# State-space products of an 8-core fusion block divided between VectorE and GpSimd

**Profile.** The page is one execution under the profiler, slowest core; times in us unless marked ns, Lnnn a source line. Parts: engine busy times, 40 slices in busy tenths (PEclk is TensorE's granted clock), DMA queues, the critical chain, the costliest instruction groups (busy, mean ns, idle before and its releaser), DMA issues.

```text
span 255.7 us, 4557 instructions; the slowest of 8 cores (251.9 to 255.7 us)
## 1 busy us (share of the span) xinstructions
PE 178.7 (70%) x1689; PEld 137.2 (54%) x1689; DVE 176.7 (69%) x424; ACT 128.6 (50%) x191; POOL 88.5 (35%) x90
## 2 busy tenths in 40 slices
PE   0000000333279998899889998896999999999993
PEld 0000000332259575344333633496998999999993
DVE  2999999999979889999998395425765431322321
ACT  5200089700255964576677778742345754444440
POOL 5000000000099951655551011033554454444441
PEclk9999999999999999999999999999799999999999
DMA  3999400000003508000000000016213022331101
GB/s 93 243 338 339 151 0 0 3 3 3 3 1 145 224 4 338 35 2 4 3 6 2 4 0 0 1 31 212 75 62 112 14 106 85 123 122 65 63 0 62
DMA packets 8181, 19.65 MB, mean 77 GB/s; under 512 B 1152, under 2 KB 4960, under 8 KB 7776
## 3 DMA queue, kind: packets, MB, share of 16 engines
q1 hardware_dynamic: 7648, 18.81, 21.6%
q10 hardware_dynamic: 512, 0.56, 1.0%
HBM read 13.72 MB, written 0.84 MB: 57 GB/s over the span
## 4 chain that ended last, share of the span: by engine, by line
PE 51%; DVE 9%; ACT 4%; DMA 3%; POOL 2%; issue 2%; DVEq 0%; ACTq 0%
PE ring L1055 8%; PE ring L999 7%; PE ring L1000 7%; PE ring L1001 6%; PE av_ps L1072 5%; ACT probs L715 3%; PE side L999 3%; DVE m_neg L876 3%; PE side L1000 3%; PE side L1001 3%; DMA gates<-gate_dram 2%; PE av_ps L1000 2%; PE av_ps L1001 2%; PE av_ps L999 2%; DMA gate_dram<-gate_t 1%
## 5 line engine op out<-in xcount | busy, mean ns | idle before, releaser
L945 POOL TENSOR_TENSOR act_l<-gated,act_h 128x384 fp32r<-128x384 f32 x36 | 36.9, 1027 | 55.1 <-ACT act_h L668 55.0
L764 DVE TENSOR_TENSOR gated<-gated,gates 128x384 f32<-128x384 f32 x32 | 19.7, 618 | 40.6 <-ACT gated L657 35.1
L497 PE MATMUL kps<-ZR,GR 128*32 128x32 f32 x256 | 7.3, 242 | 57.8 <-DVE mark L468 57.8
L876 DVE TENSOR_REDUCE m_neg<-ring 128x2 f32<-128x768 f32 x48 | 44.3, 952 | 3.5 <-PE ring L1055 2.5
L715 ACT ACTIVATE probs<-ring 128x768 f32<-128x768 f32 x48 | 37.9, 809 | 15.0 <-PE ring L1055 11.1
L497 PEld LDWEIGHTS kps<-ZR,GR 128*32 128x32 f32 x256 | 6.8, 155 | 58.2 <-issue 48.1
L1055 PE MATMUL ring<-QK 64*128 64x384 f32 x192 | 33.9, 408 | 4.5 <-ACT probs L715 2.5
L999 PE MATMUL ring<-dn_h,act_h 128*128 128x256 f32 x108 | 31.1, 288 | 2.1 <-POOL act_l L945 2.1
L1055 PEld LDWEIGHTS ring<-QK 64*128 64x128 f32 x192 | 16.3, 184 | 28.6 <-issue 12.7
L668 ACT ACTIVATE act_h<-gated 128x384 fp32r<-128x384 f32 x36 | 18.8, 523 | 25.3 <-DVE gated L764 24.0
L1000 PE MATMUL ring<-dn_l,act_h 128*128 128x256 f32 x108 | 30.8, 285 | 0.0
(11 more groups left out here) (209 smaller groups left out, 445.1 us busy)
## 6 DMA issues: line engine op xcount, KB each, us to landing
gates<-gate_dram SPq DMA_DIRECT2D x16, 384.0 KB, 3.5
up_raw<-in_w_up SPq DMA_DIRECT2D x1, 2304.0 KB, 17.9
dn_raw<-in_w_down SPq DMA_DIRECT2D x1, 2304.0 KB, 23.7
QK<-qk_h SPq DMA_DIRECT2D x8, 192.0 KB, 2.4
QK<-qk_h SPq DMA_DIRECT2D x4, 384.0 KB, 2.7
QK<-qk_l SPq DMA_DIRECT2D x8, 192.0 KB, 2.4
ws_raw<-in_w_small SPq DMA_DIRECT2D x1, 1040.0 KB, 11.3
out<-h SPq DMA_DIRECT2D x2, 384.0 KB, 2.5
```

The costliest lines, as they stand in the source:

```text
L764: dve.tensor_tensor(gated[:, u % 3, :], gated[:, u % 3, :], gates[at % GATE_RING][:, q % 2, :], ALU.mult) \
L876: read(dve.tensor_reduce(m_neg[b][:, n // NT // PART, n % NT, :, n // NT % PART], psum(what, n, b).rearrange("p (e n) -> p e n", e=2)[:, : ...
L945: pool.tensor_tensor(act_l[:, u % 3, :], gated[:, u % 3, :], act_h[:, u % 3, :].bitcast(f32), ALU.subtract).then_inc(lo_done, 1)
```

**Starting point.**

| what | before |
|---|---|
| time, median of 3 runs | 258.38 us |
| time of the profiled execution | 257.45 us |
| its span on the slowest core (core 3) | 255.7 us |
| busy: TensorE / VectorE / ScalarE / GpSimd | 178.7 / 176.7 / 128.6 / 88.5 us |
| VectorE busy, 25 to 60 us | 34.31 of 35 us |
| GpSimd busy, 25 to 60 us | 0.56 of 35 us |
| TensorE busy, 25 to 60 us / 60 to 66 us | 4.72 / 3.02 us |
| TensorE on kps, first 40 channels | 48.1 to about 50.4 us |
| landing of up_raw / dn_raw, after their issue | 17.9 / 23.7 us |
| TensorE's granted clock, 0 to 150 us | 1.00 |
| gated<-gated,gates on VectorE, 128x384, both operands in SBUF, mean | 618 ns |
| xT_l<-side,xT_h on VectorE, 128x384, one operand in PSUM | 0.56 us |
| idle time of VectorE before xT_l, for ScalarE's xT_h | 1.16 us |

**Task.**

```python
# tokens of the image: a state-space kernel, 256 channels x 64 states x 256 positions
dtA = (-exp(inv_A_real) + 1j * A_imag) * exp(log_dt)[:, None]
dA = (1 + dtA / 2) / (1 - dtA / 2)
V = exp(log(dA)[:, :, None] * arange(256))
h = 2 * einsum('chn,hnl->chl', C * B, V).real          # per batch entry, [256, 256]
h = concatenate([h, txt], axis=1)                      # 384 tokens of 256
h = h + attention(layernorm(h))                        # 16 heads, position code, own layernorm
h = h + mixture_of_experts(layernorm(h))               # 2 shared, 16 routed, 4 chosen
```

**Patch.** The channels of G are divided. GpSimd makes G for channels 84 to 127, all operands in SBUF. VectorE makes it for channels 0 to 83, with copies of the steps and the base in PSUM (held) and its cross products in PSUM (cross). GpSimd starts when the last step is there. The powers are made in another order, by squares to the 8th and products for 3, 5 to 7 and 9 to 15, with the scalar factors between them; ScalarE places powers 0 to 8 early and 9 to 15 later. The first products of the position code's angles go to ScalarE, the low part of the query and key weights goes from before the transposes to after the first norm. TensorE takes Z as the stationary side and G as the moving one, so that image is laid out by batch entry and token.

```diff
-CHUNK_SIZE = (40, 40, 32, 16)
-CHUNK_FROM = (0, 40, 80, 112)
+OWN = 84
+DVE_CHUNKS = ((0, 24), (24, 36), (60, 24))
+POOL_CHUNKS = ((84, 28), (112, 16))
+PE_CHUNKS = (
+    (0, "DVE", DVE_CHUNKS[0]),
+    (0, "POOL", POOL_CHUNKS[0]),
+    (1, "DVE", DVE_CHUNKS[1]),
+    (2, "DVE", DVE_CHUNKS[2]),
+    (1, "POOL", POOL_CHUNKS[1]),
+)
...
+            held = ps("held", [P, 2, BANK], tok)
+            cross = ps("cross", [P, 3 * BANK], tok)
...
+            held_steps = [part[:, 0:(LEVELS + 1) * OWN].rearrange("p (l j) -> p l j", j=OWN)
+                          for part in (held[:, 0], held[:, 1])]
+            held_base = [part[:, (LEVELS + 1) * OWN:(LEVELS + 2) * OWN] for part in (held[:, 0], held[:, 1])]
+            held_eighth = [kps[:, 2 * BANK - P:2 * BANK], cross[:, 2 * BANK:2 * BANK + P]]
...
+                    def place(lo, hi):
+
+                        for z, v, sign in ((ZR, VR, 1.0), (ZI, VI, -1.0)):
+                            for half in range(HALVES):
+                                rows_h = slice(half * NST, (half + 1) * NST)
+                                act.activation(z[rows_h, :, half, lo:hi], v[rows_h, :, lo:hi], ACT.Copy, scale=sign) \
+                                    .then_inc(powers_placed, 1)
...
+                    act.wait_ge(zeros_set, 2)
+                    act.wait_ge(powers_low, 1)
+                    place(0, POW // 2 + 1)
+                    act.wait_ge(scal_ready, 1)
+                    act.wait_ge(cst_in, 32)
+                    act.activation(turns[:, :, 0, :], frq[:, :, :], ACT.Identity, scale=scal[:, C_FREQ:C_FREQ + 1])
+                    act.activation(turns[:, :, 1, :], frq[:, :, :], ACT.Identity, scale=scal[:, C_FREQ:C_FREQ + 1],
+                                   bias=quarter[:, :]).then_inc(angle, 1)
...
+                    place(POW // 2 + 1, POW)
...
-                    def times(o, a, m):
-
-                        turn = len(free_at) % 2
-                        x, y = room(X[:, turn], o[0]), room(Y[:, turn], o[1])
-                        dve.wait_ge(dve_step, count[0])
+                    def after(nth):
+                        dve.wait_ge(dve_step, nth)
+
+                    def products(o, a, m, x, y):
+
                         counted(dve.tensor_tensor(o[0], a[0], m[0], ALU.mult))
-                        cross_x = counted(dve.tensor_tensor(x, a[1], m[1], ALU.mult))
+                        counted(dve.tensor_tensor(x, a[1], m[1], ALU.mult))
                         counted(dve.tensor_tensor(o[1], a[0], m[1], ALU.mult))
-                        cross_y = counted(dve.tensor_tensor(y, a[1], m[0], ALU.mult))
-                        dve.wait_ge(dve_step, cross_x)
+                        return counted(dve.tensor_tensor(y, a[1], m[0], ALU.mult))
+
+                    def sums(o, x, y):
+
                         counted(dve.tensor_tensor(o[0], o[0], x, ALU.subtract))
-                        dve.wait_ge(dve_step, cross_y)
-                        free_at.append(counted(dve.tensor_tensor(o[1], o[1], y, ALU.add)))
...
+                    def own_times(o, a, m):
+
+                        x, y = (room(cross[:, n * 3 * BANK // 2:(n + 1) * 3 * BANK // 2], part) for n, part in enumerate(o))
+                        after(count[0])
+                        after(products(o, a, m, x, y))
+                        sums(o, x, y)
...
-                    squared(power(2), power(1))
-                    by_power(2, 2)
-                    by_power(4, 4)
...
+                    crossed = square_products(power(2), power(1), aside(0))
+                    at_root.append(first_factors())
+                    after(crossed)
+                    z2 = square_difference(power(2), aside(0))
+                    after(z2)
+                    crossed = square_products(power(4), power(2), aside(1))
+                    second_factors()
+                    third = products(power(3), power(1), power(2), aside(2), aside(3))
+                    after(crossed)
+                    z4 = square_difference(power(4), aside(1))
+                    after(third)
+                    third = sums(power(3), aside(2), aside(3))
+                    after(z4)
+                    crossed = square_products(power(8), power(4), aside(0))
+                    third_factors()
+                    after(third)
+                    five = powers(V, 5, 8)
+                    five_x, five_y = (room(z[:, 1], five[0]) for z in (X, Y))
+                    fifth = products(five, powers(V, 1, 4), wide(power(4), 3), five_x, five_y)
+                    after(crossed)
+                    z8 = square_difference(power(8), aside(0))
+                    after(fifth)
+                    fifth = sums(five, five_x, five_y)
+                    after(z8)
+                    crossed = square_products(steps_of[0], power(8), aside(1))
                     dve.memset(VR[:, :, 0], 1.0)
                     dve.memset(VI[:, :, 0], 0.0)
-                    by_power(8, POW - 9)
-                    dve.wait_ge(dve_step, count[0])
-                    dve.memset(minus_half[:, :], -0.5).then_inc(powers_whole, 1)
-                    squared(steps_of[0], power(8))
+                    for part, z in zip(held_eighth, power(8)):
+                        counted(dve.tensor_scalar(part, z, 1.0, None, ALU.mult))
+                    after(crossed)
+                    z16 = square_difference(steps_of[0], aside(1))
+                    after(fifth)
+                    dve.memset(mark[:, :], 0.0).then_inc(powers_low, 1)
...
+                    crossed = square_products(steps_of[3], steps_of[2], aside(0))
+                    for part, z in zip(held_steps, (step_r, step_i)):
+                        counted(dve.tensor_scalar(part[:, 2], z[:, 2, 0:OWN], 1.0, None, ALU.mult))
+                    after(crossed + 1)
+                    z128 = square_difference(steps_of[3], aside(0))
+                    counted(dve.tensor_scalar(held_steps[1][:, 3], step_i[:, 3, 0:OWN], 1.0, None, ALU.mult))
+                    after(z128)
+                    at_steps.append(counted(dve.tensor_scalar(held_steps[0][:, 3], step_r[:, 3, 0:OWN], 1.0, None,
+                                                              ALU.mult)))
+                    nine = powers(V, 9, POW)
+                    nine_x, nine_y = (room(z, nine[0]) for z in (kps, cross))
+                    after(products(nine, powers(V, 1, POW - 8), wide(held_eighth, POW - 9), nine_x, nine_y))
+                    after(sums(nine, nine_x, nine_y))
+                    dve.memset(mark[:, :], 0.0).then_inc(powers_whole, 1)
+                    own_times(ahead(0, 1, 0, OWN), (C[:, 0, 0:OWN], C[:, 1, 0:OWN]),
+                              [part.unsqueeze(2).to_broadcast([P, OWN, BATCH]) for part in held_base])
+                    own_times(ahead(1, 2, 0, OWN), ahead(0, 1, 0, OWN), own_steps(0, BATCH, 0, OWN))
+                    own_times(ahead(2, 4, 0, OWN), ahead(0, 2, 0, OWN), own_steps(1, 2 * BATCH, 0, OWN))
+                    for first, size in DVE_CHUNKS:
+                        own_times(ahead(4, 8, first, size), ahead(0, 4, first, size),
+                                  own_steps(2, 4 * BATCH, first, size))
+                        own_times(ahead(8, 16, first, size), ahead(0, 8, first, size),
+                                  own_steps(3, 8 * BATCH, first, size))
+                        at_own.append(count[0])
                     whole_turns()
                     part_turns()
 
-                    dve.wait_ge(hi_small, 1)
-                    low_part(dve, ws_flat, 0, 2 * WMAT)
-                    dve.wait_ge(k_full, len(CHUNKS))
-                    for half in range(HALVES):
-                        dve.transpose(image[:, half].rearrange("p (w c) -> p w c", w=POW),
-                                      kps[:, :].rearrange("p (j h w) -> p h w j", h=HALVES, w=POW)[:, half])
+                    dve.wait_ge(k_full, len(DVE_CHUNKS) + len(POOL_CHUNKS))
+                    for b in range(BATCH):
+                        dve.transpose(image[:, b].rearrange("p h (a w) -> p a h w", w=POW),
+                                      kps[:, :].rearrange("p (h w a b) -> p b a h w", h=HALVES, w=POW, b=BATCH)[:, b])
...
+                    def times(o, a, m):
+
+                        x, y = room(Y[:, 0], o[0]), room(Y[:, 1], o[1])
+                        pool.wait_ge(pool_step, done[0])
+                        counted(pool.tensor_tensor(o[0], a[0], m[0], ALU.mult))
+                        cross_x = counted(pool.tensor_tensor(x, a[1], m[1], ALU.mult))
+                        counted(pool.tensor_tensor(o[1], a[0], m[1], ALU.mult))
+                        cross_y = counted(pool.tensor_tensor(y, a[1], m[0], ALU.mult))
+                        pool.wait_ge(pool_step, cross_x)
+                        counted(pool.tensor_tensor(o[0], o[0], x, ALU.subtract))
+                        pool.wait_ge(pool_step, cross_y)
```

(159 more changed lines are left out.)

25 lines of the change are left out of this document (7 added, 18 removed).

**Predicted.** VectorE was taken to bound the state-space stage up to 68 us, with everything later waiting for image. 8.8 + 0.8 - 2.2 - 1.1 + 2.3 - 0.8 + 0.5, about 8.3 us, less 0.9: gain 7.4, 251.0 us (248.0 to 254.5).

**After the run.** Faster: a run takes 3.2% less time than it did.

The changed kernel takes 249.91 us (median of 4 runs, 249.59 to 250.44) against 258.43 us for the kernel before, a ratio of 0.9676 (95% interval 0.9656 to 0.9697): faster by 8.5 us. The forecast was 251.0 us, 248.0 to 254.5.

A forecast was written before the change was run, and what follows sets the result against it.

The forecast's parts named there:

- VectorE's share: G on VectorE, 84 of 128 channels: six passes over 1408 elements fewer, 8.8 us, and twelve instructions fewer, 0.8 us.
- 1.1 us more of drains: G on VectorE: a second full drain in each of nine groups, a cost of about 1.1 us.
- the allowance: GpSimd's G: a tenth to a fifth added, ending at 58 to 61 us and last; 0.9 us off the gain.
- strongest counter-case: State-space stage: VectorE and GpSimd slow each other by half or more, image no earlier, 259.5 us; chance of slower 0.03.
- 2.1 ns an element and 0.2 us an instruction: GpSimd's price for G: six passes over 1408 elements in 42 instructions, about 26 us, from near 29.5 us.
- ten copies and scalings: VectorE in the state-space stage: added work set against the gain, about 2.2 us.
- The smaller items: Off VectorE's path before the transposes: two 384-element turn products, 1.2 us, and low part of the weights, 1.1 us.
- 0.8 us of waiting for TensorE: Before the transposes: TensorE would end about 0.8 us after the turns of the angles, and the transposes wait.
- The tail: TensorE's work after VectorE's last sum of G; it entered the forecast's sum as 0.8 us of waiting before the transposes.
- The 0.5 us forecast for the first norm: First norm: contiguous image rows were to save 0.5 us.

**Why the prediction was right, and which of its terms were not.**

**The main cause: VectorE multiplies 84 of 128 channels, and GpSimd does the other 44 beside it without slowing it.** The forecast put the gain of VectorE's share at six passes over 1408 elements (8.8 us) and twelve instructions (0.8 us) less, and 1.1 us more of drains. VectorE's time on the sequence G fell from 31.5 to 22.5 us, 9.0 us, where that sum gives 8.5. With the sharing alone taken out the kernel took 257.4 us instead of 249.9. It is worth 7.5 of the 8.5 us gained by these times, and 6.7 us by the ratios to the kernel before, as the two were timed on different occasions. What the first stage gives up reaches the end, as forecast: image waited for VectorE, everything later waits for image, and the time from the transposes to the end stayed the same (187.5 us before, 187.8 after).

**What makes the sharing possible was taken too lightly.** In the kernel before, an operation of VectorE with both operands in SBUF took 618 ns where 0.55 us were due; the forecast took this as a sign that GpSimd might need a tenth to a fifth longer, and took 0.9 us off the gain. But in the changed kernel the steps and cross products lie in PSUM, and every instruction of VectorE on G has one SBUF input. VectorE was not slowed: its 384-element product takes 0.55 us while GpSimd works and 0.55 us after. GpSimd ended at 50.2 us, where the allowance had 58 to 61. With steps and cross products put into SBUF the kernel took 260.08 us, 10.2 more: operations of 384 elements took 1.07 us while GpSimd worked and 0.56 us after it had ended. The forecast's strongest counter-case, engines that slow each other by half or more and 259.5 us, is close to what that kernel does; there VectorE's instructions take up to three times as long (168 elements 1.07 us instead of 0.32), and it depends on the place of the inputs.

**GpSimd was costed too high.** 2.1 ns an element and 0.2 us an instruction gave 26 us; it took 22.6 us (27.66 to 50.2). The price was taken from subtractions of two full tiles. Products with a step repeated over a row cost about 1.7 ns an element: from 88 to 448 elements the time from start to start grows from 0.31 to 0.91 us. The inner rows of two elements, which the forecast feared, cost nothing extra: the 88-element products lie on the line through those of 176 (0.46 us) and 448. GpSimd ended 6 us ahead of VectorE's last sum; the forecast without its allowance had two.

**The chain of powers, steps and copies was costed too high, by 1.0 us.** The forecast added 2.2 us for ten copies and scalings, and put the new order of the powers at nothing. The ten took 1.9 us, but powers, steps, factors and copies together grew by only 1.2 us. Twelve operations on small factors took 1.8 us in one block before; spread between the powers they take 1.0 us, which is most of the rest.

**The smaller items were counted in full and are worth little beside the sharing.** The angles' products on ScalarE (1.2 us) and the low part of the weights moved behind the norm (1.1 us) stood in the sum at full size, with 0.8 us of waiting for TensorE against them. VectorE waited 1.4 to 2.0 us before the transposes of kps into image. With both items put back before the transposes the kernel took 250.31 us, 0.4 more and inside the spread. Without the sharing, where VectorE has no such wait, all the smaller parts of the change together are worth 1.4 to 1.7 us. What is taken from an engine that then waits for another is only worth the part beyond the wait.

**The tail was undersized.** TensorE's work on the last 40 channels was set at 2.3 us after the last sum of G, from a run of 40 channels in the trace before. It took 2.8 to 3.4 us by core, with a gap of up to 0.7 us in which TensorE waited for no engine, and VectorE's wait became 2.1 us where 0.8 stood in the sum. With TensorE taking GpSimd's second chunk before VectorE's last one, so that only 24 channels were left after the last sum, the kernel took 249.47 us, no clear gain: the gap grew to 1.0 to 1.5 us and ended at about the same time. Why TensorE stands still there is inferred, not shown: it fits a wait for its own instructions. In the kernel before, the matmuls came in four bursts with 1.5 us and more between them, and no such gap is seen.

**The contiguous rows of image brought nothing that shows.** The 0.5 us forecast for the first norm is not there: the two subtractions of the first batch entry took 1.24 us before and 1.14 after on the same core (core 5), those of the second 0.85 and 1.11.

The errors lean both ways. The gain was set too low by the 0.9 us of allowance, 1.0 us on the chain of powers and copies and 0.5 us on G, and too high by 1.3 us of tail and 0.5 us of norm. The time, 249.91 us, is 1.1 us under the forecast. The mechanism and the main term were right; that the rest came out so near is in part these errors cancelling.

**What to carry to other kernels.**

When work is given from VectorE to GpSimd, first see that each VectorE instruction that runs beside it has at most one input in SBUF; copies of small repeated factors and scratch in PSUM (here ten copying instructions, 1.9 us) made the difference between 260.1 us and 249.9. Then look for what waits at the join: when one engine comes free earlier, another ends last (here TensorE), and taking off VectorE what stands behind its last sum is worth 0.4 us or less. More channels for GpSimd, which ends 6 us early, should bring that last sum forward, but no run tried it. Price GpSimd by the same kind of operation, products with a repeated factor apart from sums of two tiles.

**What the runs showed of the hardware that was not expected.**

- With both inputs in SBUF, VectorE beside GpSimd lost far more than GpSimd: 10.6 us on 22.5 against 3.6 us on 22.6. Which engine loses more, and why, is open. A result written to SBUF did no harm (0.32 us for 168 elements with the other factor in PSUM).
- TensorE stood still for up to 2.0 us between matmuls of one chunk, waiting for no engine, and went on 2 to 3 us after a 16 KB transfer. The pauses come after the 348th and mostly also after the 476th matmul record of the product, in either order of the chunks and also in a kernel that comes to them about 11 us later. That it waits for its instructions is inferred.
- Between 50 and 53 us the granted clock of five of the eight cores falls from 1.00 (2.4 GHz) to 0.50 (1.2 GHz): on core 5 in the stretch 51.5 to 52.0 us, right after TensorE had been idle for 3.59 us, on core 1 already while it was idle. Core 0 of the same execution, idle as long, stays at 1.00, so what decides is open. The tiny matmuls start 0.107 us apart per eight at either level, and the lower clock does not sort the cores by time: with a mean of 0.963 core 7 has the shortest span (243.7 us) and core 5 the longest (247.6 us).
